# Gathers that wait for the used blocks only, longer rings, and a bias inside the expert products

## The chip, the cores and the metric

The kernel runs on one core of one Trainium2 chip. The metric is device time in microseconds: 928.35 us is the median of three runs of the kernel before (925.17 to 928.76).

## The reference

Eight residual layers over x of 4 sequences of 256 tokens and 256 features, all float32: `x = x + f(layernorm(x))`, with f in this order: an RWKV-like time mixing; a mixture of 8 experts with one expert per token; a Mamba-like state space layer; the same 8-expert layer again; attention with 16 heads; a mixture of 32 experts with 4 experts per token; attention with ALiBi; the same 32-expert layer again. What the change touches:

```
8 experts:   idx = argmax(softmax(x @ wg));  gate = probs[idx]
             out = gate * (x @ W[idx] + b[idx])
32 experts:  w, e = top_k(softmax(x @ router.T), 4);  w = w / sum(w)
             out = sum_k w[k] * (silu(x @ gate_w[e_k].T) * (x @ up_w[e_k].T)) @ down_w[e_k].T
```

## The kernel before

Five instruction streams, one per engine, are written out by hand; each runs in order and they meet through semaphores. Tokens lie in 8 tiles of 128 (X). Two tiles ("a pair") are one sequence.

A mixture layer sorts its tokens into blocks of 128 rows, each of one expert. There are always as many blocks as could be needed: NB0 = 15 in the 8-expert layers (MOE0, MOE0B) and NBLK = 64 in the 32-expert layers (MOE1, MOE1B). The blocks that hold tokens come first, the unused ones behind them. The vector engine (DVE) ranks the tokens, SyncE (SP) stores the normed rows to DRAM, and POOL gathers each block's rows back with one indirect DMA per block (L1847, L1951) into a ring: 8 buffers with 8 experts, NXB = 4 with 32. TensorE (PE) transposes a block ("turn", L568, L915), ScalarE copies it, PE multiplies by the expert's weights (L586; L932 and L945), DVE copies the result into a ring of 4 (L1450, L1747), and SP stores it to `grouped_y`. With 32 experts the 64 blocks are a software pipeline whose turns run 3 blocks ahead of the last product, and POOL's gather j waits for the turn of block j - NXB (L1949).

Then come the gathers of expert outputs. POOL waits until the last blocks' stores have all landed (L1850, L1954), and issues one indirect DMA for each tile and chosen expert: 8 (L1853) or 32 (L1964). With 32 experts they go into a ring of NYG = 8, so gather i waits for the combine of gather i - 8. DVE adds each, weighted, into X (L1475, L1775). Between them are steps of the next layer: DVE's layer norm statistics and norm (ln_stats, ln_norm), POOL's inverse root (ln_pow, L1812), and, ahead of the ALiBi attention, the splitting of queries, keys and values into bf16 parts (split_keys, split; L424 to L427), which DVE does for sequence 0 and POOL for sequence 1, behind the gathers of tile 5. PE meanwhile does `attention(layer + 1, start=b)`: transposes (L472), keys, queries, values of sequences 0 and 1, then the scores (L797). SP sends split parts through DRAM and loads them stacked (L2028 to L2046).

In the 8-expert layers the bias has its own way: PE transposes the one-hot choice times gate (cmb, L593), ScalarE copies it (L1031), PE multiplies it by the 8 x 256 bias (L600), and DVE adds the 8 results to X (biased, L1443) before the gathered outputs are added.

## Time and profile before

| | |
|---|---|
| median of three runs | 928.35 us |
| profiled execution | 927.85 us |
| its span, first to last instruction | 926.0 us |
| PE busy | 672.2 us (73%) |
| DVE busy | 550.7 us (59%) |
| POOL busy | 401.1 us (43%) |
| ACT busy | 380.9 us (41%) |

Busy time is that of instructions that compute or issue an indirect DMA. A line of the timeline or of a group names the engine, the line of the kernel, the operation and its operands (written one <- read ones); what stands in brackets is how long the engine was idle before it and what ended that. The two stretches without TensorE work that the prediction speaks of lie behind the two 64-block loops, from 586 and from 874.6 us.

### The profile page before, as it was taken

Reading aid. Unit: us, or ns where it says so; the run is one execution under the profiler, and the core shown is the slowest. Engines: PE = TensorE matmul, PEld = TensorE weight load, DVE = VectorE, ACT = ScalarE, POOL = GpSimd, SP = SyncE. Lnnn points to the kernel's source line nnn. Section 1 sums busy time; section 2 is a strip of 40 time slices with the busy share of each in tenths; the row PEclk is TensorE's granted clock in tenths of the full one; section 3 lists DMA queues with packets and bytes.
Section 4 is the critical chain, followed back from the end, with each engine's and each line's share of the span. In section 5 each row is a group of like instructions: output and inputs, shape, how many; then the busy total and the mean of one; then the engine's idle time right before and its main releaser. Section 6 shows DMA issues by size and latency. Waiting matters only on the chain.

```text
span 926.0 us, 18355 instructions
## 1 busy us (share of the span) xinstructions
PE 672.2 (73%) x5458; PEld 546.3 (59%) x5458; DVE 550.7 (59%) x1534; ACT 380.9 (41%) x1140; POOL 401.1 (43%) x525
## 2 busy tenths in 40 slices
PE   3487578988884959888828999257799855999700
PEld 2365455655563737787727888236678744888600
DVE  5896358656544367878663444347778864444332
ACT  2201215643211217777424555116577623555300
POOL 3511540275532454330046666475540007666374
PEclk9776679999985978999758999757899956999955
DMA  8001330000001434664104555343311002555443
GB/s 315 38 12 34 98 114 7 0 1 13 12 11 41 144 91 142 199 177 112 47 1 144 182 183 182 96 129 99 95 37 31 25 23 63 179 181 182 132 126 96
DMA packets 57161, 87.85 MB, mean 95 GB/s; under 512 B 10832, under 2 KB 45400, under 8 KB 55972
## 3 DMA queue, kind: packets, MB, share of 16 engines
q1 hardware_dynamic: 44848, 46.06, 15.6%
q0 software_dynamic: 11424, 31.21, 11.9%
q10 hardware_dynamic: 800, 9.44, 3.7%
q8 instruction: 50, 0.82, 0.4%
q14 instruction: 39, 0.32, 0.1%
HBM read 56.78 MB, written 29.88 MB: 94 GB/s over the span
## 4 chain that ended last, share of the span: by engine, by line
PE 46%; DVE 20%; issue 12%; POOL 7%; DMA 6%; ACT 6%; SPq 1%; DVEq 0%; ACTq 0%; POOLq 0%
PE bank L932 10%; PE bank L945 6%; PE bank L915 3%; DMA early<-grouped_y,slot 3%; PE bank L586 3%; PE bank L622 2%; PE bank L808 2%; POOL early L1964 2%; ACT late L1181 2%; POOL early L1944 2%; PE bank L778 2%; PE bank L826 2%; DVE st L1281 2%; PE bank L671 2%; ACT late L1173 2%
## 5 line engine op out<-in xcount | busy, mean ns | idle before, releaser
L1951 POOL DMA_INDIRECT late<-normed_x,tok x128 | 121.0, 946 | 64.7 <-PE bank L915 57.1
L932 PE MATMUL bank<-arena,late 128*128 x512 | 110.0, 338 | 0.1
L1812 POOL TENSOR_TENSOR rstd<-ve,neghalf 128x2 f32<-128x2 f32 (+1 forms) x28 | 21.4, 765 | 202.9 <-DVE ve L1286 202.3
L1742 DVE TENSOR_TENSOR late<-late,bank 128x96 f32<-128x96 f32 x128 | 32.5, 254 | 108.5 <-ACT late L1245 108.5
L1608 DVE TENSOR_TENSOR late<-bank,late 128x384 f16<-128x384 f32 x128 | 71.1, 555 | 26.5 <-ACT late L1181 26.2
L932 PEld LDWEIGHTS bank<-arena,late 128*128 128x128 f32 x512 | 82.5, 195 | 4.6 <-issue 1.9
L808 PE MATMUL bank<-mats,late 128*128 128x128 f32 x384 | 71.8, 300 | 12.8 <-ACT late L1173 12.2
L1964 POOL DMA_INDIRECT early<-grouped_y,slot x64 | 61.6, 963 | 42.5 <-issue 26.2
L826 PE MATMUL bank<-vt,late 128*128 128x17 bf16 x1920 | 68.6, 172 | 15.3 <-DVE late L1623 14.8
L826 PEld LDWEIGHTS bank<-vt,late 128*128 128x128 f16 x1920 | 68.3, 98 | 19.1 <-issue 16.0
L472 PE MATMUL bank<-mats,xn 128*128 128x128 f32 x128 | 31.1, 361 | 64.2 <-DVE xn L1291 53.5
L945 PE MATMUL bank<-arena,late 96*128 x256 | 76.6, 381 | 0.0
L1239 ACT ACTIVATE late<-bank 128x256 f32<-128x256 f32 x128 | 49.0, 383 | 62.9 <-PE bank L915 62.9
L1181 ACT ACTIVATE late<-bank 128x384 f16<-128x384 f32 x128 | 63.6, 497 | 23.0 <-PE bank L808 22.9
L972 ACT ACTIVATE xT<-bank 128x256 f32<-128x256 f32 x64 | 24.2, 388 | 103.5 <-PE bank L472 102.8
L1173 ACT ACTIVATE late<-bank,nmax 128x256 f32<-128x256 f32 x128 | 61.0, 477 | 0.0
L472 PEld LDWEIGHTS bank<-mats,xn 128*128 128x128 f32 x128 | 18.3, 180 | 72.4 <-DVE xn L1291 45.8
L1775 DVE SCALAR_TENSOR_TENSOR X<-early,wts,X 128x256 f32<-128x256 f32 x64 | 32.7, 511 | 47.5 <-DMA early<-grouped_y,slot 46.1
L1172 ACT ACTIVATE late<-bank,nmax 128x128 f32<-128x128 f32 x128 | 47.4, 371 | 24.5 <-DVE nmax L1603 22.2
L915 PE MATMUL bank<-mats,late 128*128 128x128 f32 x256 | 51.1, 281 | 8.4 <-DMA late<-normed_x,tok 8.4
L808 PEld LDWEIGHTS bank<-mats,late 128*128 128x128 f32 x384 | 44.2, 153 | 21.8 <-ACT late L1173 18.9
L1747 DVE COPY late<-bank 128x256 f32<-128x256 f32 x128 | 54.3, 424 | 2.7 <-PE bank L945 1.5
(289 smaller groups left out, 1657.4 us busy)
## 6 DMA issues: line engine op xcount, KB each, us to landing
grouped_y<-late SPq DMA_DIRECT2D x143, 128.0 KB, 1.9
early<-q_parts SPq DMA_DIRECT2D x96, 64.0 KB, 2.2
arena<-in_gu_w ACTq DMA_DIRECT2D x4, 1536.0 KB, 7.4
normed_x<-xn SPq DMA_DIRECT2D x32, 128.0 KB, 1.8
q_parts<-late SPq DMA_DIRECT2D x16, 192.0 KB, 2.5
arena<-in_dn_w ACTq DMA_DIRECT2D x2, 1536.0 KB, 10.8
late<-normed_x,tok POOLq DMA_INDIRECT x143, 2.9
early<-in_f_w SPq DMA_DIRECT2D x1, 2048.0 KB
```

Source lines behind the costliest of these rows:

```text
L472: ins = nc.tensor.transpose(p[:, c * P:(c + 1) * P], xn[:, t, c * P:(c + 1) * P], ident)
L808: ins = nc.tensor.transpose(p[:, c * P:(c + 1) * P], pexp[:, n % 3, c * P:(c + 1) * P], ident)
L826: ins = mm(bank[bk][:, lo:lo + VW], w[:, n % 3, c * P:(c + 1) * P], vt[:, seq % 3, l, h * NG + g, :], start=(k == 0), stop=(k == len(todo) ...
L915: ins = nc.tensor.transpose(bank[k][:, i * P:(i + 1) * P], xb[:, c % 4, i * P:(i + 1) * P], ident)
L932: ins = mm(bank[2 + k][:, 0:2 * FI], xbT[:, k, i, :], gu_w[:, i, bass.ds(e, 2 * FI)], start=(i == 0), stop=(i == DC - 1))
L945: mm(bank[6 + k][:, 0:D], hT[:, k, :], dn_w[:, bass.ds(e, D)], start=True, stop=True).then_inc(s["down"], 1)
L1173: nc.scalar.activation(pexp[:, n % 3, P:3 * P], p[:, P:3 * P], ACT.Exp, bias=nmax[:, n % 4, 1:2]).then_inc(as_["exp"], 1)
L1181: nc.scalar.activation(p_hi[:, n % 3, :], filled_bank(("turn", n))[:, 0:3 * P], ACT.Copy).then_inc(as_["hi"], 1)
L1608: V.tensor_tensor(p_lo[:, n % 3, :], filled_bank(("turn", n))[:, 0:3 * P], p_hi[:, n % 3, :], ALU.subtract).then_inc(as_["lo"], 1)
L1747: V.tensor_copy(yb[:, c % NXB, :], bank[6 + k][:, 0:D]).then_inc(s["yb"], 1)
L1951: G.indirect_dma_start(out=xb[:, j % NXB, :], out_offset=None, in_=xn_d[:], in_offset=bass.IndirectOffsetOnAxis(ap=tok[:, j:j + 1], axis=0 ...
L1964: G.indirect_dma_start(out=yg[:, i % NYG, :], out_offset=None, in_=yg_d[:], in_offset=bass.IndirectOffsetOnAxis(ap=slot[:, i:i + 1], axis= ...
```

## The change

Three things are done, in all four mixture layers where they apply.

The waits. The number of used blocks is copied to a register-readable word on DVE. POOL reads it behind its row gathers, and waits for each of the 4 store semaphores up to the count that the used blocks make. SP also fills the three DRAM arrays `grouped_y` once with a constant ("clear", a broadcast store of 15, 15 and 64 blocks): one at the start, two behind the stores of MOE0. DVE waits for all stores of a layer later on, ahead of its third tile.

The rings. With 32 experts the ring of gathered rows has 8 buffers instead of 4 (the upper half shares its place with the one-hot table `oh`), the ring of gathered outputs 16 instead of 8, with 8 semaphores that two gathers at a time share in turn. The order behind the first 32-expert layer changes with it: POOL takes the two inverse roots behind tiles 4 and 5 (before: 2 and 4), and the biases and the split of sequence 1 behind all 32 gathers (before: behind tile 5). DVE norms pair 0 in the middle of tile 2, and pair 1 inside the split of sequence 0.

The bias. With 8 experts, each block's product starts with a one-row product: a row of ones times the expert's bias row (256 columns). The transposes, copies, bias products and additions of before go. The bias is loaded as one row of 8 KB into a place that the first layer's weights have left.

```diff
-        NXB, NYG = 4, 8
+        NXB, NYB, NYG, Y_SEMS = 8, 4, 16, 8
-        oh = mo.take(TILES, TOPK, E1)
+        oh = xb[:, NXB // 2:NXB, :].rearrange("p k n -> p (k n)").rearrange("p (t k e) -> p t k e", t=TILES, k=TOPK)
+        def used_stored(pool, used, k, before):
+            pool.wait_ge(y_out[k], ((used + (NYB - 1 - k)) >> 2) * 16 + 16 * before)
+        def y1_landed(r, i):
+            return y_in[i % Y_SEMS], 16 * (2 + i // Y_SEMS + 1 + r * TILES * TOPK // Y_SEMS)
...
@@ PE, 8 experts @@
+                    p = claim(pe, 2 + j % 2, ("y0", n), (m0["yb"], n + 1))
+                    mm(p[:, 0:D], ones[0:1, :], f0_b[:, bass.ds(cols0[j], D)], start=True, stop=False)
                     pe.wait_ge(m0["xbT"], n + 1)
-                    p = claim(pe, 2 + j % 2, ("y0", n), (m0["yb"], n + 1))
                     for c in range(DC):
-                        ins = mm(p[:, 0:D], xbT0[:, j % 2, c, :], f0_w[:, c, bass.ds(cols0[j], D)], start=(c == 0), stop=(c == DC - 1))
+                        ins = mm(p[:, 0:D], xbT0[:, j % 2, c, :], f0_w[:, c, bass.ds(cols0[j], D)], start=False, stop=(c == DC - 1))
-                for k in range(2):
-                    p = claim(pe, 6 + k, ("cmbT", r, k), (m0["cmbT"], 2 * r + k + 1))
-                    for i in range(TILES // 2):
-                        ins = nc.tensor.transpose(p[0:E0, i * P:(i + 1) * P], cmb[:, k * TILES // 2 + i, :], ident)
...
-                    mm(p[:, 0:D], cmbT[:, t, :], f0_b[:, :], start=True, stop=True).then_inc(full[bk], 1)
...
@@ DVE, 8 experts @@
+                steps.mark(V.tensor_copy(used_i[:, r:r + 1], cum[0:1, E0 - 1:E0]))
...
-                V.tensor_tensor(cmb[:, :, :], cmb[:, :, :], gate0[:, :].unsqueeze(2).to_broadcast([P, TILES, E0]),
-                                ALU.mult).then_inc(m0["cmb"], 1)
...
-                for t in range(TILES):
-                    biased(t)
                 add(layer, pair(0))
                 ln_stats(layer + 1, pair(0))
+                for j in range(NB0 - NY0, NB0):
+                    dve.wait_ge(*y0_stored(r, j))
                 add(layer, [2])
...
@@ DVE, behind the first 32-expert layer @@
                     ln_stats(layer + 1, pair(0))
-                    combine(layer, 2)
+                    for k in range(NYB):
+                        dve.wait_ge(y_out[k], 16 * (Y_BEFORE[k] + NBLK // NYB * (r + 1)))
+                    combine(layer, 2, (0, 1))
                     ln_norm(layer + 1, pair(0))
+                    combine(layer, 2, (2, 3))
                     combine(layer, 3)
                     ln_stats(layer + 1, pair(1))
-                    attention(layer + 1, start=0)
-                    ln_norm(layer + 1, pair(1))
+                    split_keys(dve, V, steps, 1, 0)
+                    split(dve, V, steps, 1, 0, meanwhile=lambda: ln_norm(layer + 1, pair(1)))
...
@@ POOL, 8 experts @@
-                for j in range(NB0 - NY0, NB0):
-                    pool.wait_ge(*y0_stored(r, j))
+                used = nc.gpsimd.value_load(used_i[0:1, r:r + 1], min_val=E0, max_val=NB0)
+                for k in range(NY0):
+                    used_stored(pool, used, k, r * len(range(k, NB0, NY0)))
+                G.tensor_tensor(used_f, neghalf[0:1, 0:1], neghalf[0:1, 0:1], ALU.add)
...
@@ POOL, 32 experts @@
-                for k in range(NXB):
-                    pool.wait_ge(y_out[k], 16 * (Y_BEFORE[k] + NBLK // NXB * (r + 1)))
+                used = nc.gpsimd.value_load(used_i[0:1, 2 + r:3 + r], min_val=B * T * TOPK // P, max_val=NBLK - 1)
+                for k in range(NYB):
+                    used_stored(pool, used, k, Y_BEFORE[k] + NBLK // NYB * r)
+                G.tensor_tensor(used_f, neghalf[0:1, 0:1], neghalf[0:1, 0:1], ALU.add)
                 for t in range(TILES):
                     for k in range(TOPK):
                         i = t * TOPK + k
+                        if i >= Y_SEMS:
+                            pool.wait_ge(*y1_landed(r, i - Y_SEMS))
...
-                    if t == 5 and attention_next(layer):
-                        for b in range(AHEAD_SEQ):
-                            attention(layer + 1, start=b)
-                        ln_pow(layer + 1, pair(AHEAD_SEQ))
-                    if t in (2, 4) and attention_next(layer):
-                        ln_pow(layer + 1, pair(t // 2 - 1))
+                    if t in (4, 5) and attention_next(layer):
+                        ln_pow(layer + 1, pair(t - 4))
+                if attention_next(layer):
+                    for b in range(AHEAD_SEQ):
+                        attention(layer + 1, start=b)
+                    ln_pow(layer + 1, pair(AHEAD_SEQ))
...
@@ SP @@
+            def clear(rows_d, n):
+                sp.dma_start(rows_d.rearrange("(b p) d -> p b d", p=P),
+                             mats[:, 0:2, :].rearrange("p a n -> p (a n)").unsqueeze(1).to_broadcast([P, n, D])).then_inc(y_clear, 16)
+            sp.wait_ge(w_in["mats"], 16)
+            clear(yg0_d[0], NB0)
...
+                        if t == TILES - HALVES and layer == MOE0:
+                            sp.wait_ge(x_ready, TILES)
+                            load("moe0", f0_b, "f0_b")
+                    sp.wait_ge(y_clear, 16 if r == 0 else 48)
...
                 if layer == MAMBA:
+                    clear(yg0_d[1], NB0)
+                    clear(yg_d, NBLK)
                     continue
```

## Rows read from the trace of the kernel before

**Rows 1.** Page, costliest groups: busy us, mean ns | idle before, releaser

```profile
L1964 POOL DMA_INDIRECT early<-grouped_y,slot x64 | 61.6, 963 | 42.5 <-issue 26.2
...
L1775 DVE SCALAR_TENSOR_TENSOR X<-early,wts,X 128x256 f32<-128x256 f32 x64 | 32.7, 511 | 47.5 <-DMA early<-grouped_y,slot 46.1
```

**Rows 2.** Timeline, end of first 64-block loop: start, us, engine, line, [idle]

```profile
570.04 0.94 POOL L1951 DMA_INDIRECT late<-normed_x,tok  x1 [0.48 <-PE bank L915]
...
575.83 0.94 POOL L1951 DMA_INDIRECT late<-normed_x,tok  x1 [0.48 <-PE bank L915]
...
584.98 0.98 DVE L1747 COPY late<-bank 128x256 f32<-128x256 f32 x2 [0.57 <-PE bank L945]
588.69 0.94 POOL L1964 DMA_INDIRECT early<-grouped_y,slot  x1 [11.92 <-DMA grouped_y<-late]
```

**Rows 3.** Timeline, from the first 64-block loop into the second attention

```profile
603.41 0.74 POOL L1812 TENSOR_TENSOR rstd<-ve,neghalf 128x2 f32<-128x2 f32 x1
...
606.04 1.12 PE L472 MATMUL bank<-mats,xn 128*128 128x128 f32 x4 [20.54 <-DVE xn L1291]
...
612.24 0.74 DVE L1281 BATCH_NORM_STATS2 st<-X 128x6 f32<-128x256 f32 x2
...
615.42 1.24 POOL L1964 DMA_INDIRECT early<-grouped_y,slot  x1
...
616.12 0.42 DVE L427 TENSOR_TENSOR late<-late 128x256 bf16<-128x256 f32 x1
...
619.47 1.12 PE L472 MATMUL bank<-mats,xn 128*128 128x128 f32 x4 [5.04 <-DVE xn L1291]
...
620.47 2.92 SPq L2041 DMA_DIRECT2D early<-q_parts  x6
...
627.81 0.22 PE L797 MATMUL bank<-early 102*128 102x128 bf16 x1
...
635.93 2.24 DVE L1775 SCALAR_TENSOR_TENSOR X<-early,wts,X 128x256 f32<-128x256 f32 x4
```

**Rows 4.** Timeline, second 64-block loop's end and the kernel's end

```profile
858.69 0.94 POOL L1951 DMA_INDIRECT late<-normed_x,tok  x1 [0.47 <-PE bank L915]
...
873.62 0.98 DVE L1747 COPY late<-bank 128x256 f32<-128x256 f32 x2 [0.57 <-PE bank L945]
877.62 0.95 POOL L1964 DMA_INDIRECT early<-grouped_y,slot  x1 [12.13 <-issue]
...
916.39 0.95 POOL L1964 DMA_INDIRECT early<-grouped_y,slot  x1 [0.30 <-issue]
...
919.20 0.48 DVE L1775 SCALAR_TENSOR_TENSOR X<-early,wts,X 128x256 f32<-128x256 f32 x1 [0.62 <-DMA early<-grouped_y,slot]
```

**Rows 5.** One line, L1450: its copies in the two 15-block loops

```profile
L1450 DVE COPY late<-bank x15: 423/424/426, 106.7 to 123.7; 128x256 f32<-128x256 f32 x15
L1450 DVE COPY arena<-bank x15: 423/424/426, 300.3 to 319.4; 128x256 f32<-128x256 f32 x15
```

**Rows 6.** Timeline, 15-block loops: copies of blocks 1 and 8, first gathers

```profile
108.80 0.42 DVE L1450 COPY late<-bank 128x256 f32<-128x256 f32 x1 [1.68 <-PE bank L586]
...
116.39 0.42 DVE L1450 COPY late<-bank 128x256 f32<-128x256 f32 x1 [0.66 <-PE bank L586]
...
126.99 0.94 POOL L1853 DMA_INDIRECT late<-grouped_y,slot  x1 [8.47 <-DMA grouped_y<-late]
...
322.29 0.94 POOL L1853 DMA_INDIRECT arena<-grouped_y,slot  x1 [10.04 <-DMA grouped_y<-arena]
```

**Rows 7.** Chain of waits, behind the first 15-block loop: start, us

```profile
124.78 3.72 PE bank L600 x16
```

**Rows 8.** Page, DMA issues: KB each, median us to landing

```profile
early<-q_parts SPq DMA_DIRECT2D x96, 64.0 KB, 2.2
arena<-in_gu_w ACTq DMA_DIRECT2D x4, 1536.0 KB, 7.4
```

**Rows 9.** DMA issues of 410 to 480 us only

```profile
early<-q_parts SPq DMA_DIRECT2D x8, 64.0 KB, 9.7
```

More of the change, by code:

```diff
@@ L226, in build @@
         hT = mo.take(2, P, parts=FI)
-        yb = mo.take(NXB, D)
+        yb = mo.take(NYB, D)
         lg1 = sb("lg1", [P, TILES, E1])
@@ L339, in build @@
         rs = {k: sem(f"rw_{k}") for k in ("diff", "mix", "silu", "td", "exp", "ab", "rb", "q", "z", "col", "fr")}
-        m0 = {k: sem(f"m0_{k}") for k in ("lg", "nmx", "sum", "cmb", "cmbT", "sel", "rank", "blk", "word", "pair", "tok",
-                                            "xbT", "yb", "biased")}
+        m0 = {k: sem(f"m0_{k}") for k in ("lg", "nmx", "sum", "sel", "rank", "blk", "word", "pair", "tok", "xbT", "yb")}
         xn0_out = [sem(f"xn0_out{r}") for r in range(2)]
@@ L344, in build @@
         y_out = [sem(f"y_out{k}") for k in range(NY0)]
-        y_in = [sem(f"y_in{k}") for k in range(NYG)]
+        y_in = [sem(f"y_in{k}") for k in range(Y_SEMS)]
         X_BEFORE = [2 * len(range(k, NB0, NX0)) for k in range(NX0)]
@@ L438, in split_keys, with split @@
                        q_rest[rows_, cols_]).then_inc(as_["kparts"], 1)
-        def split(queue, eng, steps, r, b):
+        def split(queue, eng, steps, r, b, meanwhile=None):
             seq = r * B + b
@@ L450, in split @@
                            q_rest[:, cols_]).then_inc(as_["qparts"], 1)
+                if c == 0 and meanwhile is not None:
+                    meanwhile()
             queue.wait_ge(as_["v"], seq + 1)
@@ L569, in turn_rows @@
                     ins.then_inc(full[TPB[j % 2]], 1)
+                if layer == MOE0:
+                    pe.wait_ge(w_in["moe0"], 32)
                 pe.wait_ge(m0["word"], r + 1)
@@ L1764, in moe1, with combine @@
                         combine(layer, t)
-            def combine(layer, t):
+            def combine(layer, t, ks=range(TOPK)):
                 r = (layer - MOE1) // 2
                 s = mo_s
-                for k in range(TOPK):
+                for k in ks:
                     i = t * TOPK + k
-                    dve.wait_ge(y_in[i % NYG], 16 * (2 + i // NYG + 1 + r * TILES * TOPK // NYG))
+                    dve.wait_ge(*y1_landed(r, i))
                     if k:
@@ L2074, in store @@
                     sp.dma_start(yg_d[bass.ds(j * P, P), :], yb[:, c, :]).then_inc(y_out[c], 16)
-                with sp.Fori(0, NBLK // NXB) as m:
-                    for c in range(NXB):
-                        store(NXB * m + c, c)
+                with sp.Fori(0, NBLK // NYB) as m:
+                    for c in range(NYB):
+                        store(NYB * m + c, c)
             ov = out.rearrange("(t p) d -> p t d", p=P)
```

51 lines of the change are left out of this document (16 added, 35 removed).

## The prediction

> **What bounds the kernel now.** I read the page first. Its group list shows two sides of one thing: POOL's 64 gathers of expert outputs (L1964) sit behind 42.5 us of idle time, and the vector engine's 64 combines (L1775) behind 46.1 us of waiting for exactly those gathers, while each gather is 0.96 us and each combine 0.51 us of work [rows 1]. So two stretches, one behind each 64-block layer, run at the pace of POOL issuing gathers, with TensorE idle. The timeline then says when they start. In the first layer the vector engine copies its last block out until 585.96 and the first gather goes at 588.69, after 11.92 us in which POOL waited for the last store [rows 2]. From there TensorE does nothing before 606.04 (the next layer's first transposes) and the first score product comes at 627.81 [rows 3]. In the second layer the copies end at 874.60, the first gather goes at 877.62 and the 32nd at 916.39, that is one per (916.39 - 877.62)/31 = 1.25 us; the last combine ends at 919.68 and the span at 926.0, 6.3 us of final store [rows 4]. Inside the 64-block loops POOL is not the limit: it issues a row gather in 0.94 us and then waits 0.48 us for TensorE's turn [rows 2]. In the two 15-block layers the same wait stands ahead of only eight gathers [rows 6].
>
> **How many blocks are used.** The thresholds depend on the data. Counting the reference's own routing on its inputs gives 11 and 12 used of 15 blocks, and 47 and 48 of 64. In the 64-block layers that is more than enough: the 47th or 48th store is 16 blocks, over 20 us, ahead of the end.
>
> **Second 64-block layer (end of the kernel).** POOL is in order, so the output gathers cannot pass the 64th row gather, and the row ring decides when that goes. With a ring of 4 it waits for the turn of block 59 (575.83 in the first layer [rows 2]); with 8 it waits for the turn of block 55, when gather 59 went before: 858.69 [rows 4]. It ends at 859.63. Then come the new register load, four register waits and a one-element addition. None is in the trace. Low end 0.3 us, the usual gap between gathers [rows 4]; high end 4.0 us, if load and waits each cost what POOL's nearest small operation costs (five times 0.74 [rows 3] and 0.3). I take 2.0, nearer to a single such operation with a few cheap steps round it. First output gather at 861.6 instead of 877.6: 16.0 us earlier. Nothing later takes it back: sixteen go freely until 881.6; the 17th needs tile 0 combined, and the vector engine, free at 874.60, does a combine in 2.24/4 = 0.56 us back to back [rows 3], so tile 0 is done at 876.8. It would be through all 32 at 892.5, while the gathers last until 861.6 + 31 x 1.25 = 900.4, so POOL's pace still sets the end, only shifted. With the old output ring of 8, the ninth gather would have waited for a combine that can't start before 874.60. **Term: -16.0** (-17.7 to -14.0).
>
> **First 64-block layer into attention.** Same shift: the row gather goes at 570.04, ends 570.98, output gathers start at 573.0. The small inverse root of the layer norm of sequence 0 now stands behind 20 gathers, not 12: 573.0 + 20 x 1.25 = 598.0, against 603.41 before [rows 3]. The statistics are long ready: the vector engine combines tiles 0 and 1 from 586.0 to 590.5. So TensorE's first transposes move from 606.04 to about 599.4, 6.6 us earlier. The second sequence gains more. The vector engine finishes the rest of tile 2, tile 3 and the statistics of pair 1 at 599.7 + 2 x 0.56 + 4 x 0.56 + 1.3 = 604.4. From statistics to the end of the first split half took 612.24 to 616.54 [rows 3]; of that 3.0 us is the split, so it is done at 607.5, and the norm of pair 1, moved into the split, is ready near 608 instead of 619.47 [rows 3]. TensorE is free at 607.8 by then (it had been idle 5.04 us at 619.47 [rows 3], so free at 614.4; less 6.6). So the second sequence's products, and behind them the first score, come 11.4 us earlier: 616.4 instead of 627.81. The next thing late is the query load: before, its six transfers began at 620.47, 3.9 us behind the split's first half, ran 2.9 us and took 2.2 us to land [rows 3, 8]; now 607.5 + 3.9 + 2.9 + 2.2 = 616.5, just level. POOL issues the last 12 gathers (tiles 5 to 7) and two roots until 615, then the biases and the split of sequence 1, about 10 us of work that ends some 9 us behind the first score, which is later against it than before, but its consumer is 16 heads on. **Term: -11.0** (-13 to -4; -4 if the first heads then wait for POOL's split, for the combines of tiles 4 and 5, or for the queries).
>
> The trace shows that a gather issued beside the vector engine's casts is slower, 1.24 us against 0.95 [rows 3, 4], and the change puts eight gathers of tiles 6 and 7 there: 8 x 0.3 = 2.4 us, off the path for the reason just given. The Trainium skill (SBUF — State Buffer, "SBUF: two separate sides") has a rule for it: descriptors of a POOL-issued DMA can't be written while the vector engine holds the shared port in a two-port mode. By that rule the slowdown could reach the whole of each cast, but not other engines.
>
> **The two 15-block layers.** Eight biased additions (L1443), one product of the gates, eight transposes and two copies go. They lie beside the wait for the last store and its gather, so they give nothing by themselves. Fifteen one-row products of 256 columns come into the block loop. The nearest row is the eight-row bias product: sixteen pieces, eight tiles, in 3.72 us, 0.465 each [rows 7]. TensorE has no slack in the loop: blocks 1 to 8 came every (116.39 - 108.80)/7 = 1.084 us [rows 6], so a block becomes 1.55 us. The first two blocks took 2.1 us [rows 5, 6], so there the product costs double. Block 1's copy moves from 108.80 to 110.2, block 10's (the last used) to 110.2 + 9 x 1.55 = 124.2. Before, the last copy began at 123.7 and the gather went 3.3 us later at 126.99 [rows 5, 6]; now 124.2 + 3.3 + 0.8 for the arithmetic behind the last wait = 128.3: 1.3 later. In the other layer the copies start at 300.3 [rows 5] and block 1 follows 2.1 later, so block 11 comes at 302.4 + 1.4 + 10 x 1.55 = 319.3, as the 15th did (319.4 [rows 5]), whose gather went at 322.29 [rows 6]; with the same 0.8 about 0.7 later. The earlier gathers are thus paid for with the longer loop. **Term: +2.0** together (-9 if the one-row product costs nothing, since used blocks then end 4.5 us earlier in each; +8 if it costs double throughout).
>
> **Clears and small things.** Three broadcast stores (2, 2 and 8.4 MB) enter SP's queue, the first behind the start-up loads, two behind the first 15-block layer's stores. At the pace of the large loads, 1.5 MB in 7.4 us [rows 8], the pair lasts 50 us, from about 130 to 180. Six of the eight gathers of that layer are issued beside it. A large load in flight does stretch others: 64 KB of queries took 9.7 us instead of 2.2 [rows 8, 9]. A few us on tiles 2 to 7 lie beside TensorE's first convolution of 7 us; 0 on the path. The next transfers of that queue, the stores of normed rows behind the Mamba layer's first tiles, come only at 224 (timeline of the queue), so the in-order wait on the clears costs 0 too. The Trainium skill (DMA: Bandwidth & Descriptors, "Queues, rings and completion order") says a DMA engine alternates between queue rows packet by packet; by it a gather would wait for a few clear packets, not for the whole clear, and rows 9 (late, not blocked) agree. Four small copies of the block count in the ranking chains, 0.1 us each: **+0.4** (0 to 0.8). The bias load, 8 KB, is due some 20 us after it is issued: 0.
>
> **Sum.** The profiled execution took 927.85 us for a span of 926.0; the median of three is 928.35. 927.85 - 16.0 - 11.0 + 2.0 + 0.4 = 903.25; with the 0.5 of the median, 903.7.
>
> **Rivals.**
> A, attention takes back half of its gain (the -4 end): 903.7 + 7 = 911. For it: the query load is only level with TensorE and POOL's split ends later relative to the scores. Against: its consumers are 16 heads away. Chance 0.15.
> B, the 15-block layers gain instead of losing, because the one-row product hides beside the copies: 903.7 - 11 = 893. For it: TensorE waits in the first blocks. Against: eight blocks in a row at exactly 1.084 us, a saturated engine. Chance 0.10.
> C, slower: the clears hold the gathers of the first 15-block layer until they drain. Gather 3 (130.7) would land at 180, and the second sequence's transposes, at 143.1, would start 37 us late: 903.7 + 37 = 941. It decides from 25 us of delay on. For it: 2.2 to 9.7 us in rows 9. Against: late by 7 us under a load of 11, not by its whole length. Chance 0.04.
> D, the change doesn't do what it says at the output side: the first gather still waits near the end of the loop because the register wait or load stalls POOL for some 10 us. Both large terms shrink by 10: 923. Against: such reads are small. Chance 0.05.
> Forecast 903.7, own range 898 to 909: chance 0.66.
>
> Range 894 to 914: it takes in A and most of B and leaves out C, D and the tails, under 2 in 10. Half a per cent, 4.6 us, is about what a measurement of this kernel can tell from no change: faster 0.93 (forecast, A, B, most of D), within it 0.03, slower 0.04 (C).
>
> **What would show each step.** First output gather near 573 (less the +2 that comes before) and 16 us ahead of its old place at the end; last row gather released by the turn eight blocks back; 16 gathers before the first combine; at the end gathers still every 1.25 us. First score 11 us sooner after the last block copy (30.4 instead of 41.8 us). Blocks of the 15-block loops every 1.55 us. Clears ended before 200 us. It would be wrong if POOL's gap before the first output gather were over 4 us, if the first heads waited for the split or the queries, or if a gather beside the clears landed over 10 us late with TensorE idle at it.

## The result: 2.9% slower, and the profile after

The changed kernel takes 955.49 us (median of 4 runs, 951.58 to 957.46) against 928.56 for the kernel before on the same chip (4 runs, 925.17 to 930.18): ratio 1.029, 95% interval 1.0245 to 1.0334. The forecast was 903.7 with a range of 894 to 914, so it missed in size and in sign. The profiled execution took 951.58 us for a span of 949.7.

The page of the kernel after: the clock row of the 40 slices (tenths of full speed, 24 us a slice), the chain of waits by line, and the large clear among the DMA issues.

```profile
PEclk9786555999898555799996599996789985699975
...
PE bank L928 8%; PE bank L597 6%; PE bank L941 5%; PE bank L594 4%; POOL early L1956 3%; PE bank L911 3%; PE bank L804 2%; DVE X L1761 2%; PE bank L822 2%; POOL early L1932 2%; PE bank L774 2%; ACT late L1171 2%; DVE st L1271 2%; PE bank L667 2%; DMA early<-grouped_y,slot 2%
...
grouped_y<-mats SPq DMA_DIRECT2D x1, 8192.0 KB, 32.8
```

Two places stand at 5 for three slices in a row, 5 to 7 and 14 to 16 (counting from 1); the kernel before has no such place. The chain has 10% of the span on L597 and L594: the products of the two 15-block loops, the second of them the new one-row bias product. The windows of exactly these loops say it plainly. Columns: window and length, busy us (and instructions) of PE, PEld, DVE, ACT, POOL, then granted clock, DMA share, GB/s. After:

```profile
98.80:156.60 57.80, 54.22 (x120) 31.66 (x120) 6.07 (x15) 5.75 (x15) 19.16 (x21) 0.50 0.27 78
320.00:378.00 58.00, 54.22 (x120) 31.64 (x120) 6.85 (x17) 5.75 (x15) 18.60 (x21) 0.50 0.26 77
```

And of the kernel before, its first loop in three pieces and then the whole of each:

```profile
104.00:107.00 3.00, 2.89 (x9) 2.24 (x10) 0.30 (x1) 0.40 (x2) 2.39 (x3) 0.50 0.40 109
107.00:110.00 3.00, 3.00 (x14) 2.38 (x14) 0.66 (x3) 0.77 (x2) 2.16 (x3) 0.73 0.54 160
110.00:124.00 14.00, 14.00 (x74) 10.85 (x73) 5.28 (x13) 4.21 (x11) 6.62 (x7) 1.00 0.63 189
...
99.80:124.20 24.40, 20.78 (x97) 15.91 (x98) 6.37 (x15) 5.81 (x16) 14.43 (x15) 0.82 0.52 155
293.60:319.80 26.20, 20.93 (x96) 16.48 (x97) 6.37 (x15) 5.75 (x16) 14.35 (x15) 0.82 0.48 141
```

Before, the loop began at 0.50 and rose to 1.00 in its second block. After, it is 0.50, that is 1.2 GHz, from the first block to the last. The vector engine's copies of the blocks, which answer to [rows 5]:

```profile
L1433 DVE COPY late<-bank x15: 423/425/425, 106.8 to 156.5; 128x256 f32<-128x256 f32 x15
L1433 DVE COPY arena<-bank x15: 423/425/425, 327.5 to 377.1; 128x256 f32<-128x256 f32 x15
```

A block comes every 49.7/14 = 3.55 us (3.58 in the middle of the loop), where 1.084 were read before and 1.55 were forecast. Inside one block of the changed kernel, timeline of TensorE and then of its weight loads:

```profile
107.10 1.22 PE L594 MATMUL bank<-early,mats 1*128 x2
108.25 2.08 PE L597 MATMUL bank<-early,late 128*128 x4
110.11 0.64 PE L576 MATMUL bank<-mats,late 128*128 128x128 f32 x2
110.68 1.22 PE L594 MATMUL bank<-early,mats 1*128 x2
...
107.10 0.50 PEld L594 LDWEIGHTS bank<-early,mats 1*128 1x128 f32 x2 [0.33 <-issue]
108.24 1.36 PEld L597 LDWEIGHTS bank<-early,late 128*128 128x128 f32 x4 [0.65 <-issue]
```

The reader is to compare starts, not busy times: PE looks busy for 94% of the window, because the ends of products are modelled. From the bias product to the rows' products 1.15 us pass, to the transposes 1.86, to the next bias product 0.57. Where the row count changes (128 to 1 and back) the weight load stands in "issue", 0.33 and 0.65 us, waiting for nothing that the profile shows.

The two large terms came out near their forecast size. At the join, from the first 64-block loop into the second attention (answers to [rows 2, 3]):

```profile
621.22 0.94 POOL L1939 DMA_INDIRECT late<-normed_x,tok  x1 [0.47 <-PE bank L911]
622.19 0.18 POOL L1945 TENSOR_TENSOR used_f<-neghalf 1x1 f32<-1x1 f32 x1
622.83 0.96 POOL L1956 DMA_INDIRECT early<-grouped_y,slot  x1 [0.46 <-issue]
...
636.14 0.99 DVE L1730 COPY late<-bank 128x256 f32<-128x256 f32 x2 [0.57 <-PE bank L941]
...
649.28 1.11 PE L483 MATMUL bank<-mats,xn 128*128 128x128 f32 x4 [12.61 <-DVE xn L1281]
...
657.42 0.76 PE L483 MATMUL bank<-mats,xn 128*128 128x128 f32 x4
...
667.09 0.29 PE L793 MATMUL bank<-early 102*128 102x128 bf16 x1 [4.60 <-DMA early<-q_parts]
```

The windows from the second sequence's transposes to the first score, before and then after:

```profile
619.47:627.81 8.34, 7.87 (x25) 5.57 (x26) 0.26 (x1) 1.91 (x5) 6.22 (x11) 0.52 0.57 152
657.42:667.09 9.67, 4.60 (x24) 3.35 (x24) 2.71 (x9) 3.68 (x8) 7.91 (x10) 0.98 0.74 205
```

And at the end (answers to [rows 4]):

```profile
900.16 0.18 POOL L1945 TENSOR_TENSOR used_f<-neghalf 1x1 f32<-1x1 f32 x1
...
900.80 0.96 POOL L1956 DMA_INDIRECT early<-grouped_y,slot  x1 [0.45 <-issue]
...
914.13 0.98 DVE L1730 COPY late<-bank 128x256 f32<-128x256 f32 x2 [0.57 <-PE bank L941]
...
940.05 0.95 POOL L1956 DMA_INDIRECT early<-grouped_y,slot  x1 [0.30 <-issue]
```

The first output gather now goes 13.3 us ahead of the last copies (636.14 - 622.83, and 914.13 - 900.80), where it went 3.7 and 4.0 us behind their start.

Cutting each profiled execution at the vector engine's copies (first and last start in each loop) gives a table in which every later reading stands. "Loop" is first to last copy of a 15-block loop; "gap" runs from a loop's last copy to the next loop's first (second gap: to the last copy of the first 64-block loop); "join" from there to the last copy of the second 64-block loop; "end" from there to the end of the span. All in us. Each row is one execution, and executions of one kernel differ by some us (925.17 to 930.18 before), so a difference of 1 or 2 us between rows says little. The row "the same, waits for all" is the longest of that kernel's six executions, 945.31 us against a median of 937.14.

| kernel | start | loop 1 | gap 1 | loop 2 | gap 2 | join | end | span |
|---|---|---|---|---|---|---|---|---|
| before | 106.7 | 17.0 | 176.6 | 19.1 | 266.1 | 288.7 | 51.8 | 926.0 |
| after | 106.8 | 49.7 | 171.0 | 49.6 | 259.6 | 278.0 | 35.0 | 949.7 |
| 128-row bias | 107.7 | 21.7 | 172.2 | 22.0 | 263.8 | 276.6 | 35.0 | 899.0 |
| bias as before | 106.1 | 17.7 | 179.6 | 17.3 | 264.5 | 279.5 | 35.4 | 900.1 |
| the same, output ring 8 | 106.1 | 17.5 | 176.7 | 17.0 | 264.1 | 284.8 | 40.1 | 906.3 |
| the same, waits for all | 105.8 | 17.2 | 185.5 | 17.2 | 271.2 | 294.9 | 51.6 | 943.4 |
| one-row bias + more work | 108.2 | 35.0 | 174.7 | 32.6 | 261.6 | 277.3 | 35.2 | 924.6 |

The end gave 16.8 us (forecast 16.0), the join 10.7 (forecast 11.0). The two loops took 63.2 us more and the gaps behind them gave 12.1 back: 51 us where 2.0 were forecast. What the gaps gave is nearly all at their start: VectorE's first combine came 6.15 us behind the start of the last copy before (123.70 to 129.85), and 0.34 after (156.47 to 156.81). Timeline of VectorE, before and then after:

```profile
123.70 0.43 DVE L1450 COPY late<-bank 128x256 f32<-128x256 f32 x1 [0.60 <-PE bank L586]
...
129.85 0.48 DVE L1475 SCALAR_TENSOR_TENSOR X<-late,gate,X 128x256 f32<-128x256 f32 x1 [0.90 <-DMA late<-grouped_y,slot]
...
156.81 0.87 DVE L1457 SCALAR_TENSOR_TENSOR X<-late,gate,X 128x256 f32<-128x256 f32 x2
```

By 156.81 the first output gather was long issued (145.58), as only used blocks were waited for; but VectorE copies out all 15 blocks before it combines, so the copy of the last unused block set the pace, and most of the earlier start was not used.

### The profile page after: what moved, and what is told of

It reads as the page before. It is cut to its first block, busy times and chain, and to the rows that moved or that the text cites. A ratio compares the mean times of both kernels' runs of the same rounds, so it can differ in the third digit from the quotient of the medians.

```text
span 949.7 us, 18396 instructions
## 1 busy us (share of the span) xinstructions
PE 722.2 (76%) x5470; PEld 565.0 (59%) x5470; DVE 544.4 (57%) x1520; ACT 379.0 (40%) x1136; POOL 403.0 (42%) x529
## 4 chain that ended last, share of the span: by engine, by line
PE 48%; DVE 21%; issue 11%; POOL 8%; ACT 5%; DMA 5%; SPq 1%; POOLq 0%; DVEq 0%; ACTq 0%
PE bank L928 8%; PE bank L597 6%; PE bank L941 5%; PE bank L594 4%; POOL early L1956 3%; PE bank L911 3%; PE bank L804 2%; DVE X L1761 2%; PE bank L822 2%; POOL early L1932 2%; PE bank L774 2%; ACT late L1171 2%; DVE st L1271 2%; PE bank L667 2%; DMA early<-grouped_y,slot 2%
## 5 line engine op out<-in xcount | busy, mean ns | idle before, releaser
L1798 POOL TENSOR_TENSOR rstd<-ve,neghalf 128x2 f32<-128x2 f32 (+1 forms) x28 | 21.7, 775 | 212.9 <-DVE ve L1276 212.6
L928 PE MATMUL bank<-arena,late 128*128 x512 | 110.2, 339 | 0.4
L1585 DVE TENSOR_REDUCE nmax<-bank 128x1 f32<-128x256 f32 x128 | 52.9, 413 | 0.0
## 6 DMA issues: line engine op xcount, KB each, us to landing
grouped_y<-mats SPq DMA_DIRECT2D x1, 8192.0 KB, 32.8
grouped_y<-mats SPq DMA_DIRECT2D x2, 1920.0 KB, 13.3
```

Source lines behind the costliest of these rows:

```text
L928: ins = mm(bank[2 + k][:, 0:2 * FI], xbT[:, k, i, :], gu_w[:, i, bass.ds(e, 2 * FI)], start=(i == 0), stop=(i == DC - 1))
```

## The experiments

**Is it the row count of the product, or the product?** In the first kernel the bias product has 128 rows: a sixth matrix with ones in its first row and zeros below picks the bias row out of 128 rows of the weights' memory.

```
-mm(p[:, 0:D], ones[0:1, :], f0_b[:, bass.ds(cols0[j], D)], start=True, stop=False)
+mm(p[:, 0:D], row_one[0:128, :], early[0:128, bass.ds(cols0[j], D)], start=True, stop=False)
```

> The changed kernel with the same fifteen bias products in the same place, but of 128 rows: a matrix with ones in its first row and zeros below, times the bias row with 127 rows of other numbers under it (the sums are the same). Theory R (few rows): TensorE ran both 15-block loops of the changed kernel at a granted clock of 0.50 because the one-row product in each block kept it from rising; with 128 rows the clock rises in the third block as before, blocks come every 1.55 us instead of 3.58, and the time is 899 to 906 us. Rival P (position): any product put ahead of the wait for the copied rows does it: blocks stay at 3.58 us, 955 us. Rival Q (something else in the change, such as the clears beside the loop): also 955.

Measured 902.37 us (898.54 to 906.38), ratio to before 0.9733 (0.9689 to 0.9777). Windows of its first loop:

```profile
104.00:109.00 5.00, 4.63 (x13) 3.77 (x14) 0.42 (x1) 0.95 (x3) 3.78 (x4) 0.50 0.37 108
109.00:125.00 16.00, 16.00 (x86) 13.81 (x86) 4.24 (x10) 3.83 (x10) 7.56 (x8) 1.00 0.54 160
```

The clock rises at about 109 us and a block costs 1.515 us. The same number of instructions, the same columns, 53 us less: what the forecast described is this kernel, not the changed one.

**The bias left out**, and **the bias as before** beside the waits and rings of the change. Both take the one-row product out; the second puts back what the change took away.

```
-mm(p[:, 0:D], ones[0:1, :], f0_b[:, bass.ds(cols0[j], D)], start=True, stop=False)
...
+for t in range(TILES):
+    bias(t)
...
+V.tensor_tensor(X[:, t, :], filled_bank(("bias0", base + t))[:, 0:D], X[:, t, :], ALU.add).then_inc(m0["biased"], 1)
```

> The changed kernel without any bias in the 8-expert layers (left out of the output). R and P: blocks every 1.08 us at a clock that rises, time 892 to 902 us: what waits and rings bring by themselves. Q: the loops stay at 0.50 and the time at 940 or more.

> The changed kernel with the bias computed as before (transposes of the choice, 8-row products, additions into X behind the blocks). R and P: the whole of the loss goes, 895 to 905 us, some 25 to 30 us below the kernel before. Q: 940 or more.

Measured 895.56 (891.34 to 896.84), ratio 0.9658 (0.9633 to 0.9683), and 899.16 (897.11 to 902.05), ratio 0.9685 (0.9656 to 0.9713). All that remains of the change is worth 29 us.

**The one-row product alone in the kernel before**, in place of its bias products and additions; waits, rings and orders as they were.

```
+mm(p[:, 0:D], ones[0:1, :], f0_b[:, bass.ds(cols0[j], D)], start=True, stop=False)
...
-for t in range(TILES):
-    bias(t)
...
-for t in range(TILES):
-    biased(t)
```

> The kernel before with only the one-row bias products in its 15-block loops; waits and rings as before. R and P: both loops go to 3.58 us a block, and since the gathers here wait for all 15 blocks each loop costs its whole 33 us less the 4 us of additions saved: 928.6 + 58 to 66 = 985 to 995 us. Q: 925 to 940.

Measured 996.1 (995.46 to 998.19), ratio 1.0745 (1.0718 to 1.0771); both loops again 49.7 us long. The window of the first:

```profile
104.00:156.00 52.00, 52.00 (x116) 30.71 (x115) 5.94 (x14) 5.38 (x14) 10.69 (x12) 0.50 0.22 67
```

The loss belongs to this one edit and needs nothing of the rest. It costs more here (68 us, not 51), as the gaps behind the loops give nothing back (181.3 and 266.3 us).

**8 and 64 rows.** The first experiment again with fewer rows (8; then 64 in both places).

```
-mm(p[:, 0:D], ones[0:1, :], f0_b[:, bass.ds(cols0[j], D)], start=True, stop=False)
+mm(p[:, 0:D], row_one[0:8, :], early[0:8, bass.ds(cols0[j], D)], start=True, stop=False)
```

> As the run with 128 rows, but the bias product has 8 rows, the number of the old bias product, which ran at full clock behind a warm loop. Theory R (few rows work in a third of the products, so the clock doesn't rise): 8 rows are nearly as few as 1, both loops at 0.50, blocks every 3.5 us, 950 to 957 us. Rival S (only a single row is special): as with 128 rows, 1.52 us and 902 us.

> The same with 64 rows. Under R the clock rises or doesn't rise, by how far 64 rows count; if it rises: 900 to 906 us. Rival G (each change between products of different row counts stops TensorE, 0.33 and 0.65 us in the changed kernel's trace, and these stops keep the clock low): 64 rows change as often as 1, so the stops stay and both loops stay at 0.50, 955 us.

One run each, 953.52 and 949.62. With 8 rows both loops are as with one row (49.6 us each, clock 0.50). With 64 the blocks come at the same 3.58 us, the second loop stays at 0.50, but in the first the clock rises after some 30 us:

```profile
104.00:136.00 32.00, 32.00 (x73) 19.15 (x72) 3.53 (x9) 3.46 (x9) 10.47 (x12) 0.50 0.29 83
138.00:148.00 10.00, 9.77 (x41) 6.05 (x39) 2.31 (x6) 1.53 (x4) 3.68 (x5) 1.00 0.32 97
322.00:374.00 52.00, 51.48 (x114) 30.29 (x114) 6.42 (x16) 4.98 (x13) 14.38 (x16) 0.50 0.26 76
```

So nothing is special about a single row, and at 1.2 GHz a block's time is the same with 1, 8 and 64 rows in the small product.

**Is it the rise that fails, or a fall?** Ten full products ahead of the first loop only.

```
+if r == 0:
+    for _ in range(10):
+        mm(bank[6][:, 0:D], ident, mats[:, 0:2, :].rearrange("p a n -> p (a n)"), start=True, stop=True)
```

> The changed kernel (one-row products) with ten 128-row products of 256 columns put ahead of the first 15-block loop only, in the wait for the first rows; their results go nowhere. Is it the rise that the one-row products prevent, or do they bring a high clock down? If only the rise: the first loop runs at about 1.55 us a block, 25 us less in all, about 930 us, the second loop as before at 3.58. If they bring it down: the first blocks are fast, then the loop falls back to 3.58; 950 us or more.

One run, 935.2 us, above the 930 expected, as a block cost more than the 1.55 us assumed there.

```profile
104.00:133.00 29.00, 29.00 (x123) 18.85 (x121) 5.94 (x14) 5.64 (x15) 13.94 (x16) 1.00 0.43 124
306.00:358.00 52.00, 52.00 (x115) 30.87 (x116) 5.94 (x14) 5.27 (x14) 15.33 (x17) 0.50 0.26 77
```

Entered at 2.4 GHz, the loop with one-row products keeps that clock to its end and a block costs 1.90 us; entered at 1.2 GHz, as its second loop and both loops of the changed kernel were, it does not leave it. The two changes of the row count thus cost 1.90 - 1.515 = 0.385 us a block at the full clock, nearly as much again as the product itself, and everything beyond that is the clock.

**Fewer changes of the row count.** The one-row products of four blocks go out together, into six banks instead of two.

```
+if j % 4 == 0:
+    for i in range(j, min(j + 4, NB0)):
+        p = claim(pe, 2 + i % 6, ("y0", r * NB0 + i), (m0["yb"], r * NB0 + i + 1))
+        mm(p[:, 0:D], ones[0:1, :], f0_b[:, bass.ds(cols0[i], D)], start=True, stop=False)
```

> The changed kernel, with the one-row bias products of four blocks issued together, one behind the other, ahead of the first of these blocks (six banks of outputs instead of two). The number of one-row products and their work stay; the changes between 1 and 128 rows fall from 15 pairs a layer to 4. Theory G (the stops at every change of the row count keep the clock from rising): with a quarter of the stops the granted clock leaves 0.50 some way into each loop, the blocks after that come every 1.6 to 1.9 us, and the kernel takes 905 to 918 us. Theory R (that a part of the products has one row keeps it from rising, however they are ordered): both loops stay at 0.50 from end to end; a block costs 3.58 less three quarters of the 0.98 us of stops, 2.85 us, the loops are 11 us shorter each, and the kernel takes 928 to 933 us.

One run, 911.3 us, with 15 one-row products a layer as before (up to 108 us the clock is 0.50):

```profile
108.00:113.00 5.00, 5.00 (x23) 4.02 (x22) 1.30 (x4) 1.15 (x3) 3.78 (x5) 0.80 0.52 155
113.00:123.00 10.00, 10.00 (x50) 7.94 (x49) 2.47 (x6) 2.08 (x6) 3.29 (x4) 1.00 0.48 144
```

The clock rises, at about 110 us, while the full products of four blocks run one behind the other. That one-row products are there at all, in this number, does not keep it down.

**Stops without a change of the row count.** 128-row bias products, and the next block's transposes behind the products, so that TensorE waits in each block for ScalarE's copy of the rows; then the same order with the bias left out; then that with the transposes also waiting for VectorE's copy.

```
 for j in range(NB0):
-    if j + 1 < NB0:
-        turn_rows(j + 1)
...
     ins.then_inc(full[2 + j % 2], 1)
+    if j + 1 < NB0:
+        pe.wait_ge(m0["yb"], n + 1)
+        turn_rows(j + 1)
```

(The added wait on `yb` is in the third alone.)

> The kernel with bias products of 128 rows (no change of the row count anywhere), in which TensorE waits in every block for ScalarE's copy of that block's rows: the next block's transpose stands behind the products instead of ahead of them, so the engine stands still 0.6 to 1 us a block. Theory G in its wide form (any short stop in each block keeps the clock from rising): clock 0.50 through both loops, a block of 3.3 to 3.8 us, 945 to 955 us. In its narrow form (only the stops at a change of rows do) and by theory R: the clock rises as it did with 128 rows and no stop, a block costs 2.1 to 2.5 us, and the kernel takes 912 to 920 us.

> The changed kernel with the bias of the 8-expert layers left out and the next block's transposes behind the products, so that TensorE waits about 0.87 us in every block for ScalarE's copy. At 1.2 GHz a block is then 3.2 us (the 4.24 of the kernel with 128-row bias products and this stop, less 1.06 for these), of which it stands still 27%, as much as the changed kernel does at its changes of the row count (0.98 of 3.58). If stops as such keep the clock from rising: 0.50 in both loops, copies 3.2 us apart, 940 to 945 us. If it is something at the change of the row count itself: the clock rises a few blocks in as it did with the bias, blocks of 2.2 us from there, 915 to 925 us.

> The same kernel with a second stop: the next block's transposes also wait for VectorE's copy of the products, 0.5 to 0.7 us more. TensorE stands still some 1.4 to 1.6 us of 3.8 to 4.0 at 1.2 GHz, over a third, more than at the changes of the row count. If stops as such keep the clock low: 0.50 throughout, 950 to 960 us. If not: it rises, blocks of 2.7 to 2.9 us, 925 to 937 us; then how much the engine stands still does not explain the changed kernel, and the change of the row count has an effect of its own.

One run each: 935.83, 946.83 and 967.48 us. The first lies between the two ranges expected for it, because its clock rose but a block still cost 2.64 us (the wait is 0.87 us at either clock); the other two lie 2 and 7 us above theirs. Timeline of TensorE in the second loop of the first of them, the last blocks at 1.2 GHz:

```profile
319.01 2.07 PE L595 MATMUL bank<-early,arena 128*128 x4 [0.87 <-ACT arena L1023]
320.87 1.06 PE L596 MATMUL bank<-early,mats 128*128 x2
321.73 0.63 PE L577 MATMUL bank<-mats,arena 128*128 128x128 f32 x2
323.26 2.07 PE L595 MATMUL bank<-early,arena 128*128 x4 [0.90 <-ACT arena L1023]
```

Its blocks are 4.24 us apart at 1.2 GHz, and then the clock rises, at about 108 us in the first loop and 327 us in the second:

```profile
317.00:326.00 9.00, 7.22 (x19) 4.87 (x18) 0.85 (x2) 0.77 (x2) 5.42 (x6) 0.50 0.51 131
328.00:358.00 30.00, 20.52 (x93) 15.29 (x91) 4.67 (x11) 4.21 (x11) 7.08 (x9) 1.00 0.26 79
```

Without the bias product, timeline in the second loop:

```profile
343.59 2.07 PE L594 MATMUL bank<-early,arena 128*128 x4 [0.90 <-ACT arena L1021]
...
346.96 2.07 PE L594 MATMUL bank<-early,arena 128*128 x4 [0.87 <-ACT arena L1021]
```

Blocks are 3.36 us apart, and the window of this loop has clock 0.50 to its end, as has the first:

```profile
323.00:373.00 50.00, 37.03 (x88) 24.06 (x88) 6.41 (x16) 5.37 (x14) 16.11 (x18) 0.50 0.28 84
```

The third stays at 0.50 too (loops of 58 us), here its second loop:

```profile
335.00:393.00 58.00, 38.60 (x84) 20.51 (x84) 5.94 (x14) 5.36 (x14) 14.27 (x16) 0.50 0.22 68
```

So the clock can stay low with plain waits and no change of the row count anywhere, as it did with the changed kernel's products (two kernels, one run each, all four loops). My narrow theory, that only the stops at a change of rows do it, fell; the wide one, that any stop in each block does, fell too, since one of the three kernels rose with the same wait.

The Trainium skill (TensorE: Matmul & The Clock Gate, "A second HAM failure mode: psum-queue depth-cycling") reports that short idle times between groups of products make the clock go back and forth. The rows agree in that a clock stayed low beside idle times of 0.87 us a block, in two kernels of three; the course differs, for here it stayed at 0.50 for 50 us and did not go back and forth.

**More work, the same changes.** The changed kernel with its one-row products in place, and in every block one more product, by a matrix of zeros.

```
+ins = mm(p[:, 0:D], mats[:, 5, :], early[:, bass.ds(cols0[j], D)], start=False, stop=True)
```

> The changed kernel with its one-row bias products where they are, and in every 8-expert block one more product of 128 rows and 256 columns by a matrix of zeros (it adds nothing to the sums): 1.06 us more work a block at 1.2 GHz, 0.43 us at 2.4 GHz, with the same stops at the same changes of the row count. If what keeps the clock low is how long TensorE stands still beside what it works (the block is then 4.64 us with 0.98 of stops, near the 4.24 with 0.87 of the kernel whose clock rose): the clock rises within the first 25 us of each loop and blocks of 2.3 us follow; 915 to 930 us, faster than the changed kernel although it does more. If the change of the row count itself, or a one-row product in every block, keeps the clock low: 0.50 throughout, 30 x 1.06 = 32 us more, 983 to 988 us.

Measured 930.77 us (924.05 to 932.24, 10 runs), ratio to before 1.0014 (0.9988 to 1.0041). Starts of two blocks' bias products at 1.2 GHz, then the windows of the first loop:

```profile
103.97 1.22 PE L594 MATMUL bank<-early,mats 1*128 x2
...
108.40 1.22 PE L594 MATMUL bank<-early,mats 1*128 x2
...
104.00:110.00 6.00, 6.00 (x14) 3.73 (x14) 0.42 (x1) 0.77 (x2) 4.49 (x5) 0.50 0.33 93
110.00:115.00 5.00, 5.00 (x16) 3.47 (x16) 0.42 (x1) 0.38 (x1) 3.08 (x4) 0.65 0.52 159
115.00:140.00 25.00, 25.00 (x109) 17.35 (x108) 4.67 (x11) 4.22 (x11) 5.36 (x7) 1.00 0.25 79
```

Thirty useless products make the kernel 25 us faster than the changed one: the first blocks are longer, the clock rises at about 113 us, and from there a block is 2.33 us instead of 3.58. In the second loop the clock rises too, at about 318 us, in its second block.

**What the loops did at 1.2 GHz, side by side.** The starts show what a block's full-row work takes: 320.87 - 319.01 = 1.86 us the rows' products, 321.73 - 320.87 = 0.86 a 128-row bias product. The transposes have half as many columns, so 0.43 is taken for them, an estimate. The rest of a block is standing still or a product of few rows. Blocks are distances of starts, and the time that the engine stands still is what is left of them; the profile's 0.87 in brackets is less, as it counts from a modelled end.

| kernel | block at 1.2 GHz | products of 128 rows | few-row product | stands still | clock |
|---|---|---|---|---|---|
| after | 3.58 | 2.29 | 0.86 | 0.43 | stays 0.50 |
| stop, no bias | 3.36 | 2.29 | none | 1.07 | stays 0.50 |
| two stops, no bias | 4.15 | 2.29 | none | 1.86 | stays 0.50 |
| stop, 128-row bias | 4.24 | 3.15 | none | 1.09 | rises |
| one-row bias + more work | 4.43 | 3.15 | 0.86 | 0.42 | rises |

(The 0.86 of the few-row product is the 128-row one's; in the kernel with grouped products four of them took 3.70 us at 1.2 GHz, 0.925 each with their share of one change.)

TensorE stood still longer in the fourth kernel than in the first, in us and beside its work, and yet its clock rose. So standing still alone does not explain the changed kernel, and the 0.98 us of my expectations was the wrong number: that is the weight loads' idle time, over half of which lies beside a product that is still running. What does tell the kernels with a rise from those without are the full products: second and fourth, first and fifth differ by one full product a block and by the clock. The changed kernel had its 1.29 us of one-row product and stops between them, the second 1.07 us of a plain wait, and both stayed low: for the clock the one-row product was as good as a wait. That reading fits the runs with 1 and 8 rows; the one late rise at 64 rows, in one of two loops, fits only if such a product counts for something. It is argued from these comparisons, three of the five kernels in the table have one run each, and a loop of few-row products alone, which would test it by itself, was not run.

**The waits and the rings.** From the kernel with the bias as before: the output ring back to 8 (the roots behind tiles 2 and 4), and, apart from that, the gathers waiting for all stores.

```
-NXB, NYB, NYG, Y_SEMS = 8, 4, 16, 8
+NXB, NYB, NYG, Y_SEMS = 8, 4, 8, 8
```

```
-used_stored(pool, used, k, Y_BEFORE[k] + NBLK // NYB * r)
+pool.wait_ge(y_out[k], 16 * (Y_BEFORE[k] + NBLK // NYB * (r + 1)))
```

> The kernel with the waits and rings of the change and the bias as before (899.2 us), with the ring of gathered outputs back at 8. If the ring of 16 carries a part of the gain at the join into the second attention (forecast: the outputs of pair 1 have landed when VectorE comes to them), 901 to 905 us and the first score of that attention 2 to 5 us later behind the last block's copy; if the earlier start of the gathers is all of it, 898.5 to 900.5 us.

> The same kernel (waits and rings of the change, bias as before, 899.2 us) with the gathers of outputs waiting for the stores of all blocks again, in all four layers. If the forecast's two terms for the waits are right: about 16 us come back at the end of the kernel and 8 to 11 us at the join into the second attention, 1 to 3 us at each 15-block layer at most: 922 to 930 us, near the kernel before. If the stores' wait was hidden by something else and the rings or the new order did it: 900 to 910 us.

Measured 909.66 (908.22 to 910.54), ratio 0.9804 (0.976 to 0.9849), and 937.14 (934.5 to 945.31), ratio 1.0089 (1.0046 to 1.0131). The first is faster than the kernel before by about 2%, with an interval on both sides of that, the second the same within 2%. Both cost more than expected. With the ring of 8, POOL's gathers wait for the combines:

```profile
  DVE X L1794: 24.8, 16
```

where the ring of 16 left 2.1 us in 7 waits; the table has it as 5.3 us at the join and 4.7 at the end. The earlier start and the deeper ring are one gain: 38.0 us between waiting for all and the kernel with both, of which 10.5 need the ring. With the waits for all, the end is as long as before (51.6) and the join longer (294.9 against 288.7): what else the change does there, its new order of POOL and VectorE above all, seems to lose some 6 us if the outputs are not early, though this execution was 8 us above its median. The 9 and 5 us in its two gaps against the kernel before were not traced to a cause, and may be of that execution alone.

**The order of the additions.** The kernel with the bias as before, with the additions of tiles 2 to 7 behind the statistics of pair 0.

```
-for t in range(TILES):
+for t in pair(0):
     biased(t)
 add(layer, pair(0))
 ln_stats(layer + 1, pair(0))
+for t in range(HALVES, TILES):
+    biased(t)
```

> A version meant to beat both: waits and rings of the change, bias as before, but the vector engine adds the bias of tiles 2 to 7 behind the statistics of the first pair. Six additions of 0.43 us leave the path in each 8-expert layer: 899.2 - 2 x 2.6 = 894 us. If the pair's inverse root is held by POOL's five gathers instead (they end near 128.3, the statistics would be ready at 128.5), about the same; if another wait takes their place, 897 to 899.

Measured 898.62 (894.03 to 902.29), ratio 0.9694 (0.9639 to 0.9749): no different from the 899.16 without it. Either is the version to keep: all of the change but its bias product, 29 us under the kernel before.

## Why the prediction was wrong, step by step

**Second 64-block layer: right.** Forecast -16.0; the stretch from the last copy to the end shrank from 51.8 to 35.0. The gap before the first output gather was taken as 2.0 us; from the row gather's end at 622.16 to 622.83 it is 0.67 at the first such layer, the low side of the range, and the addition in it takes 0.18 us. Gathers go every (940.05 - 900.80)/31 = 1.27 us and still set the end.

**First 64-block layer into attention: right in size, by another path.** Forecast -11.0, measured -10.7. From the end of the last copy (about 637.1) to the first score are 30.0 us, forecast 30.4; the second sequence's transposes went 20.3 us behind it, against 33.5 before. But the prediction had TensorE's second sequence and the query load come level, and named a wait for the queries as a sign of being wrong. That wait came: 4.60 us at 667.09. The load was as late as forecast (30.5 us behind the copy, against 30.0); TensorE was ready sooner, mostly as its products for that sequence ran at a granted clock of 0.98 where before, behind 5.04 us of standing still, they had 0.52. The total is right because the load, now the later of the two, was timed right; that TensorE's own path was some 5 us off did not show.

**Clears and small things: nothing against it, but not measured alone.** The first clear was out of the way; the pair, issued at 157.29 in the longer loop, landed within 32.8 us, under 200. One gather beside it came late and the vector engine waited 3.07 us at it, far from rival C's 25 us. With the bias as before, which keeps the clears, everything up to the end of the first 64-block loop took 585.2 us against 585.5. What the clears cost by themselves was not tried.

**The two 15-block layers: wrong, and it is the whole miss.** The step that failed is "The nearest row is the eight-row bias product: sixteen pieces, eight tiles, in 3.72 us, 0.465 each ... so a block becomes 1.55 us", with its upper end "+8 if it costs double throughout". The term was +2.0 and measured +51. Three things were wrong in it. That price was of eight products in a row, in a stretch without a change of the row count between them; between other products each costs 0.385 us more even at 2.4 GHz (1.90 against 1.515). It was a price at the full clock (1.00 in 124.8 to 128.5 us). The largest is the third: I had read "The first two blocks took 2.1 us", twice the rest, but carried the product's price over as if the rise that ends these blocks would come whatever the loop contains. The sum also went by the copy of the last used block (124.2), though VectorE copies all 15 before its first combine: at 1.55 us a block that costs nothing (110.2 + 13 x 1.55 = 130.4, about when the gather lands), at 3.58 it made the unused blocks count in full. With the rise the term is right, within what single executions can tell: 128-row products make it 7.6 for the loops, 1.0 at the start, less 6.7 in the gaps, +1.9. Without it the loops are 55.6 us longer than these, of which 28 x 0.385 = 10.8 would have come at the full clock and some 45 are the clock's.

The Trainium skill (TensorE: Matmul & The Clock Gate, "Why this matters for your kernels") says a product of 32 rows takes the time of one of 128. For the product alone no row here says otherwise; for a loop that goes back and forth between the two, 1.90 against 1.515 us a block does.

**Rivals.** None held. A's wait for the queries came (4.60 us), but the join still gave 10.7. B, a one-row product that hides beside the copies, was the opposite of what happened. C's delay was 3.07 us, D's gap 0.67. The case that happened, slower by way of the clock, was given no chance of its own; the 0.04 for slower was all C.

## What to carry to other kernels

In this kernel a stretch that began at 1.2 GHz got its clock back or not depending on what stood between its full-row products. So price an edit inside such a stretch at both clocks, and give the case that the rise fails a chance of its own. Keep products of one or few rows out of a tight loop of full ones: issue them together, or give them 128 rows with zeros. After an edit to a TensorE loop read the granted clock of exactly that loop first, and the starts of its products rather than its busy time.

## What the runs showed of the hardware

- Going from products of 128 rows to one of 1, 8 or 64 and back makes a block 3.58 us at 1.2 GHz, the same for all three (an estimate without a change, by the full products' times, is 3.15). With one row it costs 0.385 us a block at 2.4 GHz.
- The same loop of full products and one-row products kept 2.4 GHz where it was entered with it (29 us at 1.00, one run) and stayed at 1.2 GHz where it was not (57.8 us at 0.50).
- With waits of 0.87 us between groups of full products the clock stayed at 0.50 for 50 us; with one more full product a block and the same waits it rose (one run each).
- A register load, four waits on its value and a one-element addition took POOL 0.67 us between two indirect DMAs, the addition 0.18 of it.
